# Small matrix multiplications placed on parts of the TensorE array in a fused RWKV-and-attention kernel

**Profiler page.** How to read it: one execution, slowest core, us unless ns; L and a number is a source line. 1 busy time by engine, 2 the same in 40 slices (tenths; PEclk the granted TensorE clock), 3 DMA queues, 4 the chain that set the end, 5 groups by cost and what they waited for, 6 DMA issues and landing times.

```text
span 1795.0 us, 19587 instructions
## 1 busy us (share of the span) xinstructions
PE 1538.0 (86%) x6272; PEld 1004.9 (56%) x6272; DVE 1167.5 (65%) x2648; ACT 597.3 (33%) x1126; POOL 397.0 (22%) x259
## 2 busy tenths in 40 slices
PE   7766899889998899888999889988998889988485
PEld 5644576546654575545755466555765557554232
DVE  2895369843996449963698538974499636984131
ACT  1101225412444125432244224541255223541162
POOL 3240122222221222212222212222222122221001
PEclk9878999999999999999999999999999999999698
DMA  8332243125331262222532253312722234312500
GB/s 321 90 94 54 52 96 89 53 54 96 82 88 37 42 130 76 71 41 68 105 83 59 54 90 85 91 38 41 135 71 71 41 78 96 93 47 41 77 1 12
DMA packets 69449, 136.46 MB, mean 76 GB/s; under 512 B 7392, under 2 KB 46560, under 8 KB 68064
## 3 DMA queue, kind: packets, MB, share of 16 engines
q1 hardware_dynamic: 69344, 135.08, 32.6%
HBM read 116.20 MB, written 18.86 MB: 75 GB/s over the span
## 4 chain that ended last, share of the span: by engine, by line
PE 38%; DVE 29%; issue 22%; POOL 5%; ACT 5%; DVEq 0%; POOLq 0%; ACTq 0%
PE ps L821 15%; DVE S L665 8%; PE ps L828 7%; DVE xab L712 6%; DVE AB L660 6%; PE ps L967 4%; DVE S L674 3%; PE ps L930 3%; PE ps L872 2%; POOL S L380 2%; PE ps L949 2%; ACT PT L490 1%; PE ps L836 1%; POOL at_t L397 1%; PE ps L899 1%
## 5 line engine op out<-in xcount | busy, mean ns | idle before, releaser
L665 DVE TENSOR_TENSOR_SCAN S<-wT,s,AB 128x256 f32<-128x256 f32 x512 | 345.2, 736 | 17.0 <-DVE AB L660 2.9
L380 POOL TENSOR_TENSOR S<-S,rT 128x512 f32<-128x512 f32 (+1 forms) x128 | 209.2, 1634 | 606.7 <-DVE S L665 567.3
L930 PE MATMUL ps<-S,pick 128*128 128x256 f32 x1024 | 264.6, 404 | 49.9 <-POOL S L380 49.9
L483 ACT ACTIVATE xab<-xab,nmax 128x256 f32<-128x256 f32 x512 | 218.3, 498 | 241.0 <-DVE nmax L712 241.0
L930 PEld LDWEIGHTS ps<-S,pick 128*128 128x128 f32 x1024 | 195.6, 198 | 137.7 <-issue 100.5
L967 PE MATMUL ps<-PT,vaug_t 128*32 128x512 f32 x512 | 243.6, 598 | 3.5 <-ACT sx_t L479 2.3
L712 DVE CUSTOM_DVE_ANT_0 xab<-ps,sx_t 128x256 f32<-128x256 f32 x512 | 185.7, 418 | 62.0 <-PE ps L949 35.8
L626 DVE SCALAR_TENSOR_TENSOR xab<-ps,vec,sx_t 128x256 f32<-128x256 f32 x160 | 68.3, 478 | 173.6 <-PE ps L872 173.6
L660 DVE TENSOR_TENSOR AB<-AB,kT 128x1020 f32<-128x1020 f32 x128 | 172.4, 1347 | 2.5 <-ACT wT L465 2.1
L490 ACT COPY PT<-ps 128x1024 f32<-128x1024 f32 x128 | 128.7, 1005 | 118.9 <-PE ps L967 118.5
L949 PE MATMUL ps<-ident,xab 128*128 128x128 f32 x1024 | 135.5, 275 | 35.7 <-ACT PT L490 34.4
(11 more groups left out here) (135 smaller groups left out, 2010.2 us busy)
## 6 DMA issues: line engine op xcount, KB each, us to landing
AB<-v_scratch SPq DMA_DIRECT2D x128, 512.0 KB
Q<-q_scratch SPq DMA_DIRECT2D x64, 256.0 KB, 10.3
K<-k_scratch SPq DMA_DIRECT2D x64, 128.0 KB, 4.9
x_in_t<-in_x SPq DMA_DIRECT2D x8, 512.0 KB, 3.6
rT<-in_ctxT SPq DMA_DIRECT2D x8, 512.0 KB, 3.4
q_scratch<-kT SPq DMA_DIRECT2D x8, 512.0 KB, 3.0
q_scratch<-rT SPq DMA_DIRECT2D x8, 512.0 KB, 3.2
out_y<-at_t SPq DMA_DIRECT2D x8, 512.0 KB, 2.8
```

The source lines that it names most:

```text
L380: gp.tensor_tensor(state, state, rT[:, c:c + 1, :].to_broadcast([P, dl, T]), ALU.mult).then_inc(sem["y_low"], 1)
L483: ins = sc.activation(SM[:, (i + 1) % 2, h, :], SM[:, (i + 1) % 2, h, :], ACT.Exp, scale=-1.0, bias=nmax[:, i % 2, h:h + 1])
L665: ins = vv.tensor_tensor_scan(S[:, u % 2, k, :], wT[:, c, :], AB[:, u % NAB, k, :], begin[:, k:k + 1], ALU.mult, ALU.add)
L930: ins = mm(out, pick[:, HS - 1 - dd:HS - 1 - dd + P], S[:, u % 2, k, :], start=False, stop=(dd == HS - 1))
```

**Starting point.**

| What | Value |
|---|---|
| median of 3 runs | 1799.7 us |
| profiled execution, its own time | 1796.69 us |
| span of its trace | 1795.0 us |
| PE, DVE, ACT, POOL busy | 86%, 65%, 33%, 22% of the span |
| mean granted TensorE clock | 0.963 of full speed |
| L930 recurrence sums (PE) | 264.6 us busy |
| L967 value sums (PE) | 243.6 us busy |
| L938 scores (PE) | 100.7 us busy |
| L872 token-mix expansion (PE) | 75.1 us busy |
| L483 exponentials (ACT), last body | 4 of them per unit, 1.71 us together |
| feed-forward projection L821, 32 matmuls | 7.19 us in a middle body, 9.09 us in the first, where the granted clock had been 0.50 just before |
| K memset on POOL (L350), first item | 4.89 to 8.40 us, and the first rsqrt behind it |
| first transpose of PE | 9.88 us; the last early weight lands at 8.3 us |

**Computes.**

```python
# recurrent layer, cut
xn = ln(x);  sx = token_shift(xn)
xxx = tanh((xn + sx * maa_x) @ maa_w1)             # 5 streams x 32
xxx = matmul(xxx, maa_w2)                          # each stream 32 -> 512
x5 = xn + sx * (maa_stack + xxx)                   # 5 mixed inputs
w = exp(-exp(time_decay + tanh(x5[1] @ decay_w1) @ decay_w2))
r, k, v = x5[3] @ Wr.T, x5[0] @ Wk.T, x5[2] @ Wv.T
g = silu(x5[4] @ Wg.T)
# per head, over time t:
#   out_t = sum over k of r_t * (u * k_t v_t + s);   s = w_t * s + k_t v_t
att = group_norm(out) * gn_w + gn_b
x = x + (att * g) @ Wo.T
# feed-forward
x = x + sigmoid(xr @ ffn_Wr.T) * (square(relu(xk @ ffn_Wk.T)) @ ffn_Wv.T)

# attention layer, cut
q, k, v = x @ Wq + bq, ctx @ Wk + bk, ctx @ Wv + bv
p = softmax(q @ k.T / sqrt(16) + mask)             # 32 query heads, 8 kv heads
y = layer_norm((p @ v) @ Wo + bo + x) * gamma + beta
```

**Modification.**

- Recurrence sums: each of the four state columns of a unit now goes to its own 32 output partitions (`ps[32*k:32*k+32]`) with a 128x32 matrix of ones, where each went to all 128 partitions with a 128x128 one. Output channels therefore come in the order (column, head); the v scratch, the initial state, the bonus term (`perm` in the place of `ident`) and the group-norm reads follow that order.
- Value sums: four units are summed together, one in each 32-column group, by one call every four steps and ahead of that step's transposes. `PT` has four buffers.
- Scores: two heads with K = 64 rows each, on the two row halves, each 256 keys wide, instead of one 128-row matmul of 512 columns with a half-zero K. The K memset is gone.
- Token-mix expansion: the matmul reads the 32 rows of its stream and not 128 rows, 96 of which were zero.

```diff
+HPC = P // HS
+PICK = HPC * (2 * NQ - 1)
-    s0_in=16, prev_in=16, x_in=16, ctx_in=16, k_out=16, k4_in=128, v_out=16,
+    s0_in=16, prev_in=16, x_in=16, ctx_in=16, k_out=16, k4_in=128, v_out=16 * C,
...
-        th = sb("th_t", [P, 5, T])
+        th = sb("th_t", [P, 2, T])
-        K4 = sb("K4", [P, KVH, 2, T], F32R)
+        K4 = sb("K4", [P, KVH, T], F32R)
-        PT = sb("PT", [P, 2, E])
+        PT = sb("PT", [P, 4, 2, E])
...
-                    sp.dma_start(vscr.rearrange("(c p) t -> p c t", p=P)[:, :, 1:T],
-                                 vT[:, :, 0:T - 1]).then_inc(sem["v_out"], 16)
-                    sp.wait_ge(sem["v_out"], count(b, "v_out", 16))
+                    for c in range(C):
+                        dst = vscr[c * P:(c + 1) * P, :].rearrange("(e m) t -> m e t", e=NQ)
+                        sp.dma_start(dst[:, :, 1:T], vT[:, c, 0:T - 1]).then_inc(sem["v_out"], 16)
+                    sp.wait_ge(sem["v_out"], count(b, "v_out", 16 * C))
...
+            const(gp.memset(perm[:], 0.0))
-            heads = pick[:, HS - 1:HS - 1 + P].rearrange("p (h j) -> p h j", j=HS)[:, :, 0]
+            heads = pick[:, HPC * (NQ - 1):HPC * NQ]
+            by_channel = perm[:].rearrange("p (d h) -> p h d", h=HPC)
+            const(gp.affine_select(out=by_channel, in_=by_channel, compare_op=ALU.not_equal, fill=1.0, base=0,
+                                   pattern=[[-HS, HPC], [-1, HS]], channel_multiplier=1))
-            const(gp.memset(th[:], 0.0))
-            const(gp.memset(K4[:].bitcast(F32), 0.0))
...
-                    if past(a, "pv", i - 1):
-                        act.wait_ge(sem["pv"], count(a, "pv", i - 1))
-                    sc.copy(PT[:], tm["D"]).then_inc(sem["pt"], 1)
+                    if past(a, "pv", (i - 1) // 4):
+                        act.wait_ge(sem["pv"], count(a, "pv", (i - 1) // 4))
+                    sc.copy(PT[:, (i - 1) % 4, :, :], tm["D"]).then_inc(sem["pt"], 1)
-                    if past(a, "pv", i - 1):
-                        act.wait_ge(sem["pv"], count(a, "pv", i - 1))
+                    act.wait_ge(sem["pv"], count(a, "pv", (i - 2) // 4 + 1))
...
-                att, m = by_head(tm["A"][:, i, :]), tile_heads(mean, i)
+                att = tm["A"][:, i, :].rearrange("p (c d h) -> p c h d", d=HS, h=HPC)
+                m = tile_heads(mean, i)
+                by_chunk = m.rearrange("p (c h) -> p c h", c=C)
-                st.then(vv.tensor_reduce(m, att, AX.X, ALU.add))
+                st.then(vv.tensor_reduce(by_chunk, att, AX.X, ALU.add))
-                vv.tensor_tensor(by_head(kT_tm[:, i, :]), att, m.unsqueeze(2).to_broadcast([P, H, HS]),
+                vv.tensor_tensor(kT_tm[:, i, :].rearrange("p (c h d) -> p c h d", c=C, h=HPC), att,
+                                 by_chunk.unsqueeze(3).to_broadcast([P, C, HPC, HS]),
...
-                        sps = tm["AB"[i % 2]][:, h // 2, (h % 2) * T:(h % 2) * T + T]
+                        sps = tm["AB"[i % 2]][:, h % 2, (h // 2) * T:(h // 2) * T + T]
...
+                    p = MAA * (s % 4)
-                        ins = mm(fm["CD"[j % 2]][:, c, :], mw2[:, s // 4, c * P:(c + 1) * P], th[:, s, :],
-                                 start=True, stop=True)
+                        ins = mm(fm["CD"[j % 2]][:, c, :], mw2[p:p + MAA, s // 4, c * P:(c + 1) * P],
+                                 th[p:p + MAA, s // 4, :], start=True, stop=True)
...
                 if q == 0:
                     if past(b, "att", c):
                         pe.wait_ge(sem["att"], count(b, "att", c))
-                out = ps[:, 4, (c % 2) * T:(c % 2) * T + T]
+                half_bank = slice((c % 2) * T, (c % 2) * T + T)
                 if q == 0:
-                    mm(out, ident[:], tok_fm[:, c, :], start=True, stop=False)
+                    mm(ps[:, 4, half_bank], perm[:], tok_fm[:, c, :], start=True, stop=False)
+                at_ = HPC * (NQ - 1 - q)
                 for k in range(DH):
-                    dd = q * DH + k
-                    ins = mm(out, pick[:, HS - 1 - dd:HS - 1 - dd + P], S[:, u % 2, k, :], start=False, stop=(dd == HS - 1))
+                    ins = mm(ps[32 * k:32 * k + 32, 4, half_bank], pick[:, at_:at_ + 32], S[:, u % 2, k, :],
+                             start=False, stop=(q == NQ - 1))
                 ins.then_inc(sem["red"], 1)
 
             def scores(a, i):
...
-                    ins = mm(tm["AB"[i % 2]][:, h, :], Q4[:, 2 * kv + h, qt * P:(qt + 1) * P],
-                             K4[:, kv, :, :].rearrange("p a t -> p (a t)"), start=True, stop=True)
+                    for h2 in range(2):
+                        rows = slice(64 * h2, 64 * h2 + 64)
+                        ins = mm(tm["AB"[i % 2]][:, h2, h * T:(h + 1) * T], Q4[rows, 2 * kv + h, qt * P:(qt + 1) * P],
+                                 K4[rows, kv, :], start=True, stop=True)
...
-            def sums(a, i):
-                if 2 <= i < AUNITS + 2:
-                    kv = (i - 2) % KVH
-                    pe.wait_ge(sem["pt"], count(a, "pt", i - 1))
-                    if kv % 4 == 0:
-                        if past(a, "ot2", (i - 2) // 4):
-                            pe.wait_ge(sem["ot2"], count(a, "ot2", (i - 2) // 4))
-                    at_ = 32 * (kv % 4)
-                    for t in range(2):
-                        ins = mm(ps[at_:at_ + 32, 5, :], vaug[:, t, kv, :], PT[:, t, :], start=(t == 0), stop=(t == 1))
-                    ins.then_inc(sem["pv"], 1)
+            def sums(a, n):
+                gs = n % (KVH // 4)
+                pe.wait_ge(sem["pt"], count(a, "pt", 4 * n + 4))
+                if past(a, "ot2", n):
+                    pe.wait_ge(sem["ot2"], count(a, "ot2", n))
+                for t in range(2):
+                    for j in range(4):
+                        ins = mm(ps[32 * j:32 * j + 32, 5, :], vaug[:, t, 4 * gs + j, :], PT[:, j, t, :],
+                                 start=(t == 0), stop=(t == 1))
+                ins.then_inc(sem["pv"], 1)
...
                         scores(a, i + 1)
                     if b is not None and i == 1:
                         pe.wait_ge(sem["bonus"], count(b, "bonus", 1))
-                    late = i > 3 and i % 4 == 2
                     if a is not None:
+                        if 5 <= i < AUNITS + 2 and (i - 2) % 4 == 3:
+                            sums(a, (i - 2) // 4)
                         turns(a, i)
-                        if not late:
-                            sums(a, i)
                     if b is not None and i == 1:
                         pe.wait_ge(sem["gate"], count(b, "gate", 1))
                     if b is not None and 1 <= i <= UNITS:
                         reduce(b, i - 1)
-                    if a is not None and late:
-                        sums(a, i)
                     if b is not None and i == UNITS + 1:
                         pe.wait_ge(sem["att"], count(b, "att", C))
                         if a is not None:
...
-        "s0": np.ascontiguousarray(a["ctx_2048"][:, 2:2 + HS].reshape(B, C, P, HS).transpose(0, 2, 1, 3)),
+        "s0": np.ascontiguousarray(a["ctx_2048"][:, 2:2 + HS].reshape(B, C, P, HS).transpose(0, 2, 1, 3)
+                                   .reshape(B, P, C, DH, NQ).swapaxes(3, 4).reshape(B, P, C, HS)),
```

More of the change, by code:

```diff
@@ L51 @@
     x2T_ps=1, x2T=1, x2T_high=1, q_ps=1, q_hi=1, q_lo=1,
-    sc_ps=AUNITS, neg=AUNITS, pr=AUNITS, pt_ps=AUNITS, pt=AUNITS, pv=AUNITS,
+    sc_ps=AUNITS, neg=AUNITS, pr=AUNITS, pt_ps=AUNITS, pt=AUNITS, pv=SETS,
     ot=SETS, ot_ps=SETS, ot2=SETS, at=SETS,
@@ L76, in build @@
         ident = sb("ident", [P, P])
-        pick = sb("pick", [P, P + HS])
+        pick = sb("pick", [P, PICK])
+        perm = sb("perm", [P, P])
         hones = sb("hones", [P, P])
@@ L207, in unit_in @@
                         alone()
-                src = vscr[c * P:(c + 1) * P, :].rearrange("(h e d) t -> h e (d t)", e=NQ, d=DH)[:, q, :]
+                src = vscr[c * P:(c + 1) * P, :].rearrange("(e h d) t -> e h (d t)", e=NQ, d=DH)[q]
                 sp.dma_start(AB[:, u % NAB, :, :].rearrange("p d t -> p (d t)"),
@@ L301, in body @@
                             at_ = h2 * 64 + part * 16
-                            sp.dma_start(K4[at_:at_ + 16, :, h2, :].bitcast(F32),
+                            sp.dma_start(K4[at_:at_ + 16, :, :].bitcast(F32),
                                          kscr[part % 2].rearrange("(g k) t -> k g t", k=HS)).then_inc(sem["k4_in"], 16)
@@ L445, in before @@
                     p = MAA * (s % 4)
-                    sc.activation(th[p:p + MAA, s, :], ps[p:p + MAA, 2 + s // 4, 0:T], ACT.Tanh).then_inc(sem["th"], 1)
+                    sc.activation(th[p:p + MAA, s // 4, :], ps[p:p + MAA, 2 + s // 4, 0:T], ACT.Tanh).then_inc(sem["th"], 1)
                 act.wait_ge(sem["proj_ps"], count(b, "proj_ps", VS + 1))
```

**Outcome.** The edit cost 2.3% of the run time.

The changed kernel took 1840.19 us in the median of four runs (1836.3 to 1840.85 in three of them) against 1797.54 us: a ratio of 1.0232, 95% interval 1.0198 to 1.0267. It is slower by some 42 us. The fourth, disturbed run of 2162.53 us is left out of the ratio. The profiled execution took 1840.85 us, with a span of 1839.1 us. TensorE is busy for 1368.4 us where it was 1538.0, VectorE as before (1168.8 and 1167.5 us), and the mean granted clock of TensorE fell from 0.963 to 0.807.

A forecast was written before the change was run, and what follows sets the result against it. VectorE was taken to set the pace in the recurrence, ScalarE in the last body after the change. Last body 11, recurrence end 12, start-up 1.5, less 12 for the clock: about 12 us gained, 1787 us, range 1768 to 1806.

The forecast's parts named there:

- Expansion on 32 rows: no gain: Token-mix expansion: reading 32 rows streams the same columns, so it was put at no gain.
- The column groups: End of the recurrence: four side by side, reduction about 0.5 us instead of 1.97, packed value sums near 1.9 us.
- The last body: Last body, no recurrence: four units take 14 us instead of 17.8; four sets save 15 us, less 4 for clock.
- The clock term: Last body: 4 us taken off the 15 us saving for a lower granted clock.
- The end of the recurrence: Behind the recurrence: shorter reduction gains 1.5 us in each of 8 bodies, 12 us; lower clock costs 12 us.
- Start-up: Start of the kernel: a gain of about 1.5 us from the missing K memset.
- The rival: Behind the recurrence: column groups don't run side by side, pack 7.4 instead of 1.85 us, about 1835 us; slower 0.15.

**Why the prediction was wrong.**

**The direction was wrong: forecast was a gain of 12 us (1787 us, range 1768 to 1806), measured a loss of 42 us (1840.19 against 1797.54 us). The main cause is a stall of TensorE where its loop jumps back to the top.** In the changed kernel TensorE stands for 2.65 to 3.44 us before the first transpose of a body, five times and 14.9 us together, with the data ready and no wait in the profile. Its granted clock falls to about half behind that (0.51 between 1066 and 1071 us), so that the matmuls that follow take longer. The kernel before has no such gap in the same place. At each of the five, a 16 KB packet of instructions starts 0.2 to 0.5 us after TensorE's last matmul, and the transposes start 1.3 to 1.6 us after it has landed; in the kernel before the packet starts 2.9 us or more before the last matmul ends. The stall comes from where the loop's instructions lie, which the change moved: it splits each scores matmul in two (64 TensorE instructions more in a body). The kernel before with nothing but that split took 1824.16 against 1798.25 us and had five stalls of 13.7 us together; the changed kernel with 128 idle semaphore increments in its first body, which move the unchanged loop, had none and took 1813.65 us, a ratio of 1.0096 to the kernel before in place of 1.0232. The step that failed is that the sum counted only engine time, waits and the clock: it put what TensorE's instructions themselves may cost at nothing. That cost was about 24 us.

The Trainium skill describes such a stall on its page Runtime: NRT & Kernel Launch, section Instruction fetch mechanics: prefetch runs in sequence, and a taken branch to a target outside the window of two pages has to fetch the target's page first. The packets at the ten stalls fit that. With that window, and a page of 256 instructions by the same section, every jump back of this loop would stall, as a body has some 1600 matmuls and weight loads; here the measurement decides, and six kernels jump back with no gap over 0.31 us. The loop's position decides between them, and by which rule wasn't found.

**"Expansion on 32 rows: no gain" missed a cost.** The prediction put the expansion at nothing because it streams the same columns. But each change between 32-row and 128-row matmuls took 0.19 us from start to start (1.92 for 1.73 us in an expansion, 7.11 for 6.91 us in the projection beside it), and two expansions side by side only let TensorE wait 1.75 instead of 0.99 us, behind which the V projection ran 8.86 instead of 7.17 us. Alone in the kernel before, the 32-row expansion made it 1826.38 against 1802.51 us (ratio 1.0151). With the expansion undone in the changed kernel freed of its stall (and of the beta row of the last layer norm, to make room), the time went from 1.0096 to 1.0018 of the kernel before. Why it costs 1.5% in the one and 0.8% in the other isn't known. The Trainium skill, page TensorEngine Tiling (Array Packing), section Key Properties, says that changing the tiling mode drains TensorE; the 0.19 us on either side of each expansion fits that, though no run shows a drain as its cause.

**The column groups ran side by side as forecast, and the gain didn't come.** VectorE bounds the recurrence: its busy time in 94 us stayed at 90.73 us (91.78 before) while TensorE's fell from 85.28 to 65.01 us, and a middle recurrence got no shorter. A reduction takes 0.64 us at the full clock, not 1.97. The value sums of four units take 2.87 to 3.67 us together, 3.64 in most packs, where one unit alone took 1.85; 3.64 us at a granted clock of 0.50 is about what 1.85 us at the full clock comes to, so the groups share the time, but no pack was granted the full clock throughout. The forecast had about 1.9 us for a pack.

- The last body was to give 15 us less 4 for the clock, and gave 0.9 (139.2 for 140.1 us). The clock term was too small: the granted clock is 0.67 there where it was 0.98, eight transposes take up to 1.98 us in place of 1.06, and the value sums of four units 3.33 to 3.64 us in place of the forecast's 1.9. A cycle of four units takes 16.8 us (1764.54 to 1781.37 us, between two copies of the summed output) where it took 17.8 and was forecast at 14, with ScalarE as the bound. In that cycle 8.1 us of the chain are TensorE's; with its one slow group of transposes (1.96 us) and its slow sums (3.57 us) at 1.06 and 1.85 us the cycle would be about 14.2 us, an estimate that puts the miss on the clock. And the sum left out what the low clock does behind the last unit: the 16 matmuls of the final projection take 9.81 us in place of 7.13.
- The end of the recurrence was to give 1.5 us a body and lose as much again to the clock. The loss is larger. From the start of GpSimd's last product to the transposes it takes 6.2 us in five of the seven bodies with attention and 5.40 us in the best, and took 5.5 us in six of them before: the reduction gives 0.9 us, and the pack of value sums, at 3.64 to 3.67 us in those five, takes more. In the ten us behind the context load the granted clock is 0.76 to 0.86 where it was 1.00, and in the next ten it is 0.83 in six bodies where it was in two. In the kernel before, the tails of those two took 49.3 us and the other steady ones 47.6; now five take 49.9 to 50.1. Together the tails cost 10.6 us, and the forecast put this place at nothing.
- Start-up gave 0.5 us and not 1.5 (the first v store at 38.62 for 39.08 us). The first transposes do start 2.2 us earlier (7.70 for 9.88 us), but behind the 32-row expansion the V projection takes 8.86 us in place of 7.17.

**The rival's time was near, its reason false.** It gave 1835 us if the column groups ran one after the other. They don't: eight matmuls of a reduction take 0.64 us at the full clock and not 1.97. With the stall and the 32-row expansion taken out and the packing kept, the kernel took 1803.45 against 1802.51 us.

**What to carry to other kernels.**

Look at the first instruction behind a loop's jump back before and after a change that adds or drops instructions: where it shows "issue" idle with the data ready and an instruction packet under way, TensorE may be waiting for its own code. Here 128 idle increments ahead of the loop removed five such stalls. Packing small matmuls where another engine sets the pace buys idle time, and the granted clock may fall with it (from 1.00 to 0.76 here, and to 0.67 in the last body); count its gain only where TensorE is on the chain, at the clock it will be granted there. A matmul on fewer rows between full ones isn't free even when nothing else changes.

**What was not expected of the hardware.**

- The place of the same TensorE loop was worth 26 us in 1840: 1840.19 us in one place, 1813.65 and 1815.77 us when moved by 127 and 191 instructions (counted in the assembled program).
- Splitting 32 matmuls a body into halves, with the same columns streamed, cost 1.5%: of the 22.4 us between the two traces 19.5 lie in the body starts, where the five stalls are.
- At all ten stalls, in two kernels, a 16 KB packet of instructions starts 0.05 to 0.6 us after TensorE's last matmul ends; at the 30 jumps back of the other six kernels it starts 2.3 to 3.0 us before that, and the longest gap is 0.31 us.
- A stall costs more than its own length: five of 14.9 us together go with body starts 24.5 us longer (263.7 for 239.2 us in the same loop moved). Behind the one of 3.44 us the eight matmuls of L867 took 3.78 us in place of 2.60; a single transpose takes 273 ns at the full and 476 ns at half the clock.
- Changing between 32-row and 128-row matmuls: 0.19 us each way.
